# One block for all four stages, halves of the rows staggered at the first feed forward, stores on SyncE

## What was changed

The four functions no longer open blocks. Each returns one function per engine, and a single block at the end runs the four of each engine one after another. The barriers between the stages are gone. The semaphores of the layernorm and of the feed forward exist once for each stage that uses them. At the first feed forward the gate and up products of steps 0 to 2 are done for rows 0 to 255 first; then rows 256 to 511 are turned, and the same steps are done for them. The low part of weight piece 2, the bfloat16 masks and the scaled `bqk` move on VectorE from the first stage to behind the low parts of the turned rows. The small constants (`c_ge`, `c_in`, `c_dn`) move to behind the codes of piece 2, the copy of the second branch moves ahead, and GpSimd adds the bias `lb` later. TensorE's filler products wait for the third piece's codes. All four stores to `scratch` are issued by SyncE, where two were issued by ScalarE. The gelu table and the weights of attention b are asked for earlier. The diff, with the pure changes of indentation left out, cut to its core:

```diff
@@ -133,6 +139,14 @@
         for name in SIGNALS + LASTING:
             s[name] = ctx.enter_context(nc.semaphore(name))
-        stage_signals = range(s[SIGNALS[0]].num, s[SIGNALS[-1]].num + 1)
-        assert len(stage_signals) == len(SIGNALS)
+        shared = s
+        def signals_of(stage, names):
+            own = {name: ctx.enter_context(nc.semaphore(f"{name}_{stage}")) for name in names}
+            return {**shared, **own}
+        first_feed = signals_of("first_feed", FEED_SIGNALS)
+        second_rows = signals_of("second_attention", ROW_SIGNALS)
+        second_feed = signals_of("second_feed", FEED_SIGNALS)
         con = sb("con", [P, C_ALL])
@@ -265,8 +279,6 @@
             return bank((6, 4)[n] + kt)
-        def transpose_rows(pe, columns, wait_products, parts):
+        def transpose_rows(s, pe, columns, tiles, n=0):
-            keep_clock(bank(0), wait_products)
-            for n, tiles in enumerate(parts):
                 for j in tiles:
                     pe.wait_ge(s["xn_ready"], j + 1)
@@ -274,5 +286,4 @@
                         ins = nc.tensor.transpose(turned_bank(n, kt)[:, j * P:(j + 1) * P], columns(xn[:, j, :], kt), ident)
                 ins.then_inc(s["xt_ready"], 1)
-                keep_clock(bank(0), 1)
@@ -504,5 +513,5 @@
                     t4 = tok.rearrange("p (j c w) -> p j c w", j=RT, c=CH)
                     back = scratch.rearrange("c (q w) -> c q w", w=D)
-                    for j in range(QT):
+                for j in range(RT):
                         dst = scratch[:, j * P * CH:(j + 1) * P * CH].rearrange("c (p w) -> p c w", w=CH)
                         sp.wait_ge(s["a_tok_ready"], j + 1)
@@ -516,10 +525,5 @@
                                          ).then_inc(s[f"a_back{o}"], 16)
-                    sp.wait_ge(s["x_rows_in"], 16)
-                    sp.wait_ge(s["tables_in"], 16)
-                    sp.wait_ge(s["attn_b_weights_in"], 16 * 3)
-                @block.gpsimd
-                def _(pool):
+            def gpsimd(pool):
                     nc.gpsimd.memset(half_neg[:], -0.5).then_inc(s["constants_set"], 1)
                     nc.gpsimd.memset(zeros[:], 0.0).then_inc(s["constants_set"], 1)
@@ -537,11 +541,10 @@
                                                 ).then_inc(s["a_rstd_ready"], 1)
-                    pool.wait_ge(s["a_xt_ready"], 1)
+                pool.wait_ge(s["weight_f32_ready"], 1)
                     pool.wait_ge(s["attn_a_weights_in"], 16 * 5)
                     xt3 = xna[:].rearrange("p j (t c) -> p (j t) c", c=CH)
                     nc.gpsimd.tensor_tensor(xt3, xt3, lb.unsqueeze(1).broadcast_to([P, RT * CH, CH]), ALU.add
                                             ).then_inc(s["a_xn_biased"], 1)
-                @block.scalar
-                def _(act):
+            def scalar(act):
                     scale_a = float(HCH) ** -0.5
                     blocks = a_qkv_blocks.rearrange("p (b w t c) -> p b w t c", b=2, w=3, c=HCH)
@@ -600,14 +603,10 @@
                         h = slice(m * RT * D // 2, (m + 1) * RT * D // 2)
                         nc.scalar.activation(att2[:, h], bank(2 + m), ACT.Square).then_inc(s["a_sq_ready"], 1)
-                    t4 = tok.rearrange("p (j c w) -> p j c w", j=RT, c=CH)
-                    for j in range(QT, RT):
-                        act.wait_ge(s["a_tok_ready"], j + 1)
-                        act.dma_start(scratch[:, j * P * CH:(j + 1) * P * CH].rearrange("c (p w) -> p c w", w=CH), t4[:, j]
-                                      ).then_inc(s[f"a_stored{j // QT}"], 16)
+                nc.scalar.activation(asked[:], half_neg[:, 0:1], ACT.Gelu_apprx_tanh
+                                     ).then_inc(first_feed["gelu_table_asked"], 1)
                     for n in range(1, EARLY):
                         weight_hi(act, n)
-                @block.tensor
-                def _(pe):
+            def tensor(pe):
                     pe.wait_ge(s["clock_words_set"], 1)
                     keep_clock(bank(0), 20)
@@ -847,15 +845,7 @@
                     scale_powers()
                     decode_codes(dve, link, 0)
-                    link(nc.vector.tensor_copy(masks[:], con[:, C_ID:C_ID + P + MQK + MKQ]))
-                    back = 2.0 ** -(X_EXP + W_EXP)
-                    link(nc.vector.tensor_scalar(c_ge[:], pow2[:, 0:1], back, None, ALU.mult))
-                    link(nc.vector.tensor_scalar(c_in[:], rpow2[:, 0:1], 2.0 ** (I_EXP - X_EXP - 2 * W_EXP - 14), None,
-                                                 ALU.mult))
-                    link(nc.vector.tensor_tensor(c_dn[:], pow2[:, 0:1], pow2[:, 1:2], ALU.mult))
-                    link(nc.vector.tensor_scalar(c_dn[:], c_dn[:], pow2[:, 2:3], 2.0 ** -(W_EXP + I_EXP),
-                                                 ALU.mult, ALU.mult))
-                    dve.wait_ge(s["attn_b_weights_in"], 16 * 3)
-                    link(nc.vector.tensor_scalar(bqk[:], bqk[:], 2.0 ** (X_EXP + WB_EXP), None, ALU.mult))
+                dve.wait_ge(s["a_branch_t_ready"], 2)
+                for f in range(HALVES):
+                    nc.vector.tensor_copy(second_half(brt, f, 0), second_turned(f, 0)).then_inc(s["a_second_t_out"], 1)
                     TH = RT * CH // 2
@@ -866,7 +856,4 @@
-                    dve.wait_ge(s["a_branch_t_ready"], 2)
-                    for f in range(HALVES):
-                        nc.vector.tensor_copy(second_half(brt, f, 0), second_turned(f, 0)).then_inc(s["a_second_t_out"], 1)
                     decode_values(dve, 0)
                     decode_codes(dve, link, 1)
@@ -906,8 +893,13 @@
                     weight_lo(dve, 1)
                     decode_codes(dve, link, 2)
+                back = 2.0 ** -(X_EXP + W_EXP)
+                link(nc.vector.tensor_scalar(c_ge[:], pow2[:, 0:1], back, None, ALU.mult))
+                link(nc.vector.tensor_scalar(c_in[:], rpow2[:, 0:1], 2.0 ** (I_EXP - X_EXP - 2 * W_EXP - 14), None,
+                                             ALU.mult))
+                link(nc.vector.tensor_tensor(c_dn[:], pow2[:, 0:1], pow2[:, 1:2], ALU.mult))
+                link(nc.vector.tensor_scalar(c_dn[:], c_dn[:], pow2[:, 2:3], 2.0 ** -(W_EXP + I_EXP),
+                                             ALU.mult, ALU.mult))
                     decode_values(dve, 2)
-                    weight_lo(dve, 2)
-                    add_attention(dve, 0)
-            nc.all_engine_barrier(sems_to_clear=stage_signals)
+            return Engines(sync, gpsimd, scalar, tensor, vector)
@@ -932,12 +925,10 @@
                 return bank(4 + j // per_bank)[:, j % per_bank * D:(j % per_bank + 1) * D]
-            with nc.Block() as block:
-                @block.sync
-                def _(sp):
+            def sync(sp):
                     if not last:
+                    sp.wait_ge(s["a_summed"], 16)
                         sp.dma_start(wb32, b_qkv_t.rearrange("(k p) w n -> p k (w n)", p=P)
                                      ).then_inc(s["b_weights_f32_in"], 16)
-                        sp.wait_ge(s["b_weights_f32_in"], 16)
                     if last:
                         sp.wait_ge(s["f_done"], tiles)
@@ -988,8 +978,18 @@
                     inter_hi(NST - 1)
-                @block.tensor
-                def _(pe):
-                    transpose_rows(pe, lambda r, kt: r.rearrange("p (m k) -> p k m", k=KT)[:, kt],
-                                   4 if last else 9, parts)
+            def tensor(pe):
+                if last:
+                    pe.wait_ge(s["var_ready"], 1)
+                    keep_clock(bank(0), 4)
+                else:
+                    pe.wait_ge(s["codes_decoded"], EARLY)
+                    keep_clock(bank(0), 11)
+                def even_and_odd(r, kt):
+                    return r.rearrange("p (m k) -> p k m", k=KT)[:, kt]
+                transpose_rows(s, pe, even_and_odd, parts[0])
+                keep_clock(bank(0), 1)
                     def hidden(m, i, o, part=None):
@@ -1042,4 +1042,11 @@
                             ins.then_inc(s["down_used"], 1)
+                opening = 0 if last else 3
+                for i in range(opening):
+                    hidden(0, i, gate_bank(i), parts[0])
+                    hidden(1, i, up_bank(i), parts[0])
+                if not last:
+                    transpose_rows(s, pe, even_and_odd, parts[1], 1)
                     for i in range(NST + LAG):
                         if i < NST:
@@ -1047,10 +1054,7 @@
                                 pe.wait_ge(s["inter_ready"], i - 2)
-                            for part in parts if i == 0 else (None,):
-                                gate_ends = hidden(0, i, gate_bank(i), part)
-                                if part is None or part is parts[-1]:
-                                    gate_ends.then_inc(s["gate_ready"], 1)
-                                up_ends = hidden(1, i, up_bank(i), part)
```

(110 more changed lines are left out.)

1676 lines of the change are left out of this document (830 added, 846 removed).

## What the kernel has to compute

```python
x = x + attn_a(layernorm(x))      # 16-channel tokens, windows of 8, softmax, 3-tap convolution,
                                  # projection, a layernorm over 16 channels; its result is transposed
x = x + ffn(layernorm(x))         # weights from 4-bit codes and scales, 256 -> 2048 -> 256
x = x + attn_b(layernorm(x))      # 16 heads of 16 channels, rotary embedding, causal
x = x + ffn(layernorm(x))         # the same weights again

def ffn(x):
    gate = einsum('th,nh->tn', x, Wg)
    up = einsum('th,nh->tn', x, Wu)
    inter = gelu(gate) * up
    return einsum('tn,hn->th', inter, Wd)
```

## Baseline

| | before |
|---|---|
| median of 3 runs | 251.48 us (249.29 to 251.51) |
| profiled execution | 249.59 us |
| its span on the slowest core | 247.8 us |
| spans of the 8 cores | 243.6 to 247.8 us |
| granted TensorE clock, mean, die 0 and die 1 | 0.921, 0.923 |
| TensorE busy | 206.7 us (83%) |
| VectorE busy | 179.2 us (72%) |
| ScalarE busy | 95.6 us (39%) |
| GpSimd busy | 36.5 us (15%) |

### Its profile

One profiled execution on the slowest core, in us unless ns is written; L12 is line 12 of the kernel. 1 busy time (PEld: TensorE's weight loads), 2 busy tenths in 40 slices (PEclk: granted clock), 3 DMA queues, 4 the chain that ended last, 5 costly groups with the idle time before them and its releaser, 6 DMA issues. The chain is left out here.

```text
span 247.8 us, 4200 instructions; the slowest of 8 cores (243.6 to 247.8 us)
## 1 busy us (share of the span) xinstructions
PE 206.7 (83%) x1599; PEld 146.9 (59%) x1599; DVE 179.2 (72%) x381; ACT 95.6 (39%) x154; POOL 36.5 (15%) x40
## 2 busy tenths in 40 slices
PE   8489999886004999999989997799899766999993
PEld 3179999875001745646555662356577542888882
DVE  3759989988967799999999645678767663244242
ACT  2316101033032364545366422143689953223330
POOL 3400000000001100000000002132499851000000
PEclk9959999999555799999999999999999957899999
DMA  6756950000452300000000000003600000000001
GB/s 131 231 153 203 229 129 18 0 0 3 51 106 94 132 0 3 1 0 3 0 0 1 3 0 9 0 27 113 148 5 3 6 1 0 3 0 3 0 0 45
DMA packets 17291, 11.49 MB, mean 46 GB/s; under 512 B 9571, under 2 KB 14835, under 8 KB 17267
## 3 DMA queue, kind: packets, MB, share of 16 engines
q1 hardware_dynamic: 12566, 10.63, 15.7%
q10 hardware_dynamic: 4704, 0.58, 1.6%
HBM read 9.81 MB, written 1.38 MB: 45 GB/s over the span
## 5 line engine op out<-in xcount | busy, mean ns | idle before, releaser
L1008 PE MATMUL banks<-row_memory,w_hi 128*128 128x256 f16 (+1 forms) x264 | 56.5, 324 | 0.0
L261 PE MATMUL banks<-w_hi 128*128 128x512 f16 x73 | 23.8, 464 | 22.3 <-PEq L911 18.1
L1034 PE MATMUL banks<-w_hi,arena 128*128 128x256 f16 x192 | 35.1, 273 | 1.5 <-DVE arena L1085 1.4
L1008 PEld LDWEIGHTS banks<-row_memory,w_hi 128*128 128x128 f16 x264 | 26.2, 99 | 14.1 <-ACT row_memory L961 0.9
L1085 DVE TENSOR_TENSOR arena<-arena 128x512 f16<-128x512 f32 x24 | 16.5, 688 | 22.0 <-ACT arena L975 22.0
L1008 PE MATMUL banks<-row_memory,w_lo 128*128 128x256 f16 (+1 forms) x132 | 32.1, 325 | 0.0
L261 PEld LDWEIGHTS banks<-w_hi 128*128 128x128 f16 x73 | 7.9, 113 | 32.7 <-issue 27.9
L968 ACT ACTIVATE arena<-banks,c_ge 128x512 f32<-128x512 f32 x24 | 16.3, 680 | 28.1 <-PE banks L1008 28.1
L397 ACT ACTIVATE w_hi<-wf 128x1024 f16<-128x1024 f32 x12 | 12.7, 1057 | 31.9 <-DVE wf L378 22.7
L670 PE MATMUL banks<-arena,con 128*128 128x128 f32 x200 | 24.2, 276 | 1.0 <-DVE arena L423 1.0
L249 POOL TENSOR_TENSOR rstd<-veps,half_neg 128x2 f32<-128x2 f32 (+1 forms) x4 | 3.3, 829 | 143.9 <-DVE veps L242 143.9
(11 more groups left out here) (176 smaller groups left out, 326.7 us busy)
## 6 DMA issues: line engine op xcount, KB each, us to landing
arena<-in_b_qkv_t SPq DMA_DIRECT2D x1, 1280.0 KB, 5.6
arena<-in_gate_scale_t SPq DMA_DIRECT2D x4, 256.0 KB
arena<-in_up_scale_t SPq DMA_DIRECT2D x4, 256.0 KB
arena<-in_down_scale_t SPq DMA_DIRECT2D x4, 256.0 KB
row_memory<-in_x SPq DMA_DIRECT2D x4, 128.0 KB, 3.4
con<-in_consts SPq DMA_DIRECT2D x1, 512.0 KB, 16.0
row_memory<-in_x_rows SPq DMA_DIRECT2D x1, 512.0 KB, 13.1
xna<-scratch SPq DMA_DIRECT2D x4, 128.0 KB
```

Of the source, the lines that this page charges most:

```text
L261: nc.tensor.matmul(o, w_hi[0][:, F - P:F], w_hi[0][:, F - ROWS:F], start=True, stop=True)
L1008: ins = nc.tensor.matmul(o[:, g * rows:(g + 1) * rows][:, cols], w[:, c:c + P], xx[:, kt, cols], start=n == 0, stop=n == 3 * KT - 1)
L1034: ins = nc.tensor.matmul(down_tile(j), v[i % R][:, g * rows + j * P:g * rows + (j + 1) * P], w[:, c:c + D], start=False, stop=end and v is ...
```

## Timing with the edit

New time over old: 0.9894, so faster.

| | before | after |
|---|---|---|
| median of 5 runs | 251.13 us (249.29 to 251.51) | 247.88 us (247.33 to 250.09) |
| ratio | | 0.9894, 95% interval 0.9844 to 0.9943 |
| profiled execution, its span on the slowest core | 249.59 us, 247.8 us | 247.33 us, 245.4 us |
| spans of the 8 cores | 243.6 to 247.8 us | 241.3 to 245.4 us |
| granted TensorE clock, die 0 and die 1 | 0.921, 0.923 | 0.933, 0.935 |

The account below looks back on a forecast made before the run. It took TensorE and VectorE as both nearly full in the first feed forward, with two later barriers on the path. Sum: 251.5 - 3.1 (barriers) - 0.3 (end) - 0.5 (first feed forward) = 247.6 us, range 244.5 to 250.8.

Parts of the forecast that it names:

- the two barriers between the later stages: Before the second attention and last feed forward: VectorE's 1.50 and 1.62 us of idle time go, about 3.1 us gained.
- The end: At the very end of the kernel: one barrier fewer gives perhaps 0.3 us.
- the early start of the first feed forward: First gate product near 77 instead of 83.59 us; the 6.5 us won turn into TensorE's wait before the first down products.
- the entrance of the first feed forward: From first attention-row addition to first low part of `inter`: stage given 0 to 1 us of gain, 0.5 in the sum.
- The first addition: Attention rows on VectorE before the first feed forward: start near 72 instead of 75.62 us, an estimate.
- The second half's low parts: On VectorE after the 36 opening products: 77 + 3.9, then about 2.1 us for turning and casting, so near 83 us.
- The work put behind these low parts: On VectorE: 1.9 us (low part of piece 2, masks, bqk), so decoding begins at about 84.9 instead of 84.71 us.
- The way to the other side: TensorE idles 3 to 5 us before the first down products, its clock halves, VectorE starts later; time 252.0 us.
- The main term: The two barriers before the second attention and the last feed forward, about 3.1 us of gain.

## Afterwards

### Why the prediction was right, and where it was right by luck

The forecast was 247.6 us and the measured median is 247.88 us, a ratio of 0.9894 (0.9844 to 0.9943). The forecast took 3.9 us off; by the ratio 2.7 us came off. The medians lie only 0.3 us from each other also because the kernel before came out at 251.13 us and not at the 251.5 us that the forecast started from.

- **The main cause is the two barriers between the later stages.** The forecast gave them 3.1 us, by VectorE's idle times of 1.50 and 1.62 us before the norms. The stretches over these two places became 1.47 and 2.05 us shorter on the mean of 8 cores. With these two barriers put back into the changed kernel the ratio to before was 0.9984 (0.9934 to 1.0034): the gain was gone. On one core the part of the kernel from the first feed forward's rows out on took 94.5 us with them and 90.5 us without.
- **The end.** One barrier fewer behind the last store was given 0.3 us. The stretch from the last row out to the end of the span fell from 4.16 to 3.39 us, 0.8 us. No run puts this barrier back.
- **That the early start of the first feed forward would not pay was right.** The forecast said that 6.5 us won at the first gate product would turn into a wait of TensorE ahead of its first down products. On the slowest core the first product came 6.3 us earlier (83.59 to 77.31 us), TensorE then stood 2.43 us ahead of the down products, and the first low part of `inter` was made at 94.09 us where it had been made at 91.93 us. From there on the stretch to the first rows out was 56.5 to 56.7 us on the mean core in every kernel that was run, before and after. VectorE sets it: VectorE has no wait in its first 45.1 us, in any of the kernels. But TensorE is close behind. Before the change it had waits of 0.58 and 0.80 us in this stretch; after it, on the slowest core, it worked without a gap from 94.84 us to the last steps.
- **The step that failed is the entrance of the first feed forward.** The forecast put the first addition of attention rows near 72 us, 9.1 us behind the first token row (62.95 us on the core it was read from), and the first low part of `inter` 20.1 us behind that (84.9 + 7.2 - 72), 29.2 us in all. By its own figures that is no gain, yet 0.5 us were entered. Measured on the mean core were 10.7 + 21.4 = 32.1 us, where the kernel before took 28.7 us: a loss of 3.5 us.
  - The first addition came 1.6 us later than forecast, because the way of the rows through DRAM and back was put at nothing. VectorE was done with its other work and stood 1.50 us on the slowest core, 1.3 us in the mean, for these rows. The way was nearly as long before the change, hidden behind VectorE's other work: by the DMA packets of the traces the first half's rows had been read back 9.3 to 10.1 us behind the first token row before, and 9.8 to 10.7 us after. So the 9.1 us of the forecast could not be had.
  - The second half's low parts ended 12.6 us behind the first addition, where 11 us were forecast (83 - 72). Of the 1.6 us between the two, 1.1 us are the clock: the 36 opening products were taken at 0.11 us, 3.9 us in all, but TensorE had stood 3.58 us behind its fillers, the granted clock was 0.50 until 81.6 us, and on the slowest core they took 6.2 us. With 20 fillers instead of 11 the opening ran at full clock on all cores and the first low part came 1.1 us earlier. The other 0.5 us stay open.
  - The work put behind these low parts took 1.6 us, where 1.9 us were forecast.
- **The parts of this loss, each undone alone in the changed kernel.** With the second half's rows turned ahead of the opening the stretch from the first addition to the first low part of `inter` was 19.5 us instead of 21.4 us; with the low part of piece 2, the masks and bqk ahead of the second half's low parts it was 19.7 us; with 20 fillers instead of 11 it was 20.3 us. With all three it was 18.7 us and the time 246.09 us, a ratio of 0.9786 (0.9746 to 0.9826). Before the change it was 16.0 us. The time of each one alone (247.06, 247.81 and 247.1 us) is not apart from the change's, so for these three the traces speak and not the times.
- **What made up for it was not in the sum.** The first stage reached its first token row 1.2 us earlier (61.0 to 59.8 us). Some 1.2 us of VectorE's work was moved away from there (the masks took 0.39 us, five small ones 0.15 to 0.21 us each), which fits, but no run isolates it, and this moment varies by over 2 us between cores. The last feed forward was 0.6 us shorter. On the slowest cores the granted clock over its first 7.5 us of products was 0.81 before (210.0 to 217.5 us) and 1.00 after (209.6 to 217.1 us), and with the barriers put back this stage took 36.4 instead of 35.4 us on the same core: this gain, too, is the barriers'. The two later hand-overs and the end together gave 0.9 us more than forecast.
- **The way to the other side** came true in part. The forecast said that TensorE's wait ahead of the down products could bring the clock to half and the time to 252.0 us. The clock did fall in the opening and again behind that wait (0.52 from 91.9 to 97.4 us). The first fall cost 1.1 us on the mean core. The second made TensorE late by 1.8 us on the slowest core, which was just its slack: this core lost 0.05 us, one other core 0.96 us, and the mean core 0.13 us.

The main term was right, but that the total came out so near is luck: the entrance of the first feed forward, forecast at 0.5 us of gain, lost 3.5 us from the first token row on, and this term was off by 4.0 us. Four small terms made up for most of it: 0.4 us more at the two later hand-overs, 0.5 us at the end, 0.6 us in the last feed forward and 1.2 us in the first stage, 2.7 us together.

Two parts of the change stay untested by themselves. The barrier of the first hand-over was not put back; VectorE had stood 1.29 us at it before, and what it gave lies inside the entrance, which lost 3.5 us all the same. The stores were not given back to ScalarE. By the traces the last store packet ended 7.9 us behind the first token row before and 7.7 us after, so the way through DRAM gained little; and on the slowest core VectorE's wait of 1.63 us for ScalarE's high part of a weight piece, which had stood behind ScalarE's stores, is gone.

### What to carry to other kernels

An earlier start of the fuller engine was worth nothing here, since the other full engine was not started earlier too: follow both chains to the first instruction at which they meet (here the first low part of `inter`), and count everything that has been moved ahead of it. A barrier between stages was worth the idle time that stood in front of the first instruction behind it on the path, plus what TensorE's clock lost there, and both can be read from the timeline. When work is taken out from in front of an instruction, look up when its data can be there: the wait that the work had hidden (here the way through DRAM) comes out. When products are staggered behind a pause, take them at both clock rates before summing.

### What the runs showed of the hardware

The granted clock fell behind short pauses, and not on every core. In the run with all three edits each core issued 20 fillers, stood 0 to 1.45 us ahead of the first turned rows and then 1.46 to 1.66 us ahead of the second ones. The opening ran at full clock on the four cores whose first pause was 0, 0.83, 1.04 and 1.13 us, and partly at half on those with 1.11, 1.40, 1.44 and 1.45 us. With 20 fillers alone, where the first pause was 0 to 1.89 us and the second is not there, all 8 cores kept full clock.

A GpSimd addition of two SBUF tensors held up a VectorE operation of two SBUF inputs to its end. The change moved it from the start of the first stage to its end. Before, core 4:

```profile
10.49 0.23 DVE L760 TENSOR_TENSOR bd<-shifted 128x64 f32<-128x64 f32 x1
...
10.61 2.34 POOL L542 TENSOR_TENSOR xna<-xna,a_row 128x1024 f32<-128x1024 f32 x1 [2.56 <-DMA a_row<-in_a_rows]
...
10.75 2.29 DVE L761 TENSOR_TENSOR bd<-bd,shifted 128x64 f32<-128x64 f32 x1
```

After, core 1:

```profile
52.59 2.41 POOL L546 TENSOR_TENSOR xna<-xna,a_row 128x1024 f32<-128x1024 f32 x1 [44.55 <-DVE wf L389]
...
52.82 2.47 DVE L375 SCALAR_TENSOR_TENSOR mag<-mag 128x256 int32<-128x256 int32 x1
...
66.52 0.42 DVE L375 SCALAR_TENSOR_TENSOR mag<-mag 128x256 int32<-128x256 int32 x1
```

The same VectorE operation (L375) takes 2.47 us while GpSimd adds and 0.42 us otherwise; before, L761 took 2.29 us beside it, where the same operation takes 0.23 us after the change (L759). So 2.1 us of VectorE's time are lost in either place, and by these rows moving the addition gained nothing; no run moves it alone. The Trainium skill states this in "SBUF — State Buffer", section "SBUF: two separate sides": VectorE and GpSimd share one pair of ports under an exclusive lock held for a whole instruction, and a VectorE operation with two SBUF inputs is one that needs it. The traces agree.
